# Attention with a fused feed-forward layer on 8 cores: the third chunk's output blocks get a score bank, and the last chunk evicts transposed P ahead of exponentials

## What was changed

In the third chunk a row of L columns is cut at L - 512 and no longer at 512 or 1024. Its second piece then always has 512 columns and fills only `ps[2]`, and output blocks 15 to 30, those worked in that chunk, go to `ps[3]`. They no longer wait for the query normaliser's logarithm, and queries no longer wait for them; output block 15 waits for the last exponential ahead of the third chunk, and the second piece of the last chunk waits for the eviction of block 30. ScalarE evicts these blocks after the first exponential of a half and not ahead of it. In the last chunk ScalarE evicts a batch of transposed P ahead of the exponential of the same step, and not behind it.

```diff
@@ def pieces(u)
-                m = 512 if L <= 1280 else 1024
+                m = L - 512 if L <= 1536 else 1024
                 out += [(r, 0, m), (r, m, L)]
@@ banks of the output blocks
+    def beside_scores(o):
+        return 15 <= o < 31
+
     def o_bank(o):
+        if beside_scores(o):
+            return ps[3]
         if o < 46:
             return ps[6]
@@ scalar_program, for each u
-            if pr == 0 and o_of(n - 1) is not None:
+            if pr == 0 and o_of(n - 1) is not None and not beside_scores(o_of(n - 1)):
                 evict_y1(o_of(n - 1))
             for k, (r, a, b) in enumerate(cut):
...
-                if two and evicts:
+                if (two or u >= 96) and evicts:
                     evict_p(u - 2, k)
                 e.wait_ge(s_max, pc + 1)
                 e.activation(p_in(u)[:, p + a:p + b], scb[pc % 2][:, 0:b - a], AF.Exp,
...
-                if not two and evicts:
+                if not two and u < 96 and evicts:
                     evict_p(u - 2, k)
...
+                if (pr, k) == (0, 0) and o_of(n - 1) is not None and beside_scores(o_of(n - 1)):
+                    evict_y1(o_of(n - 1))
@@ tensor_program, query(n)
-                if o_of(n - 3) is not None:
+                if o_of(n - 3) is not None and not beside_scores(o_of(n - 3)):
                     e.wait_ge(s_y1ev, o_of(n - 3) + 1)
@@ tensor_program, output(o)
-                e.wait_ge(s_qln, min(o + (20 if o < 32 else 22), NN))
+                if o == 15:
+                    e.wait_ge(s_exp, first_piece[64])
+                if not beside_scores(o):
+                    e.wait_ge(s_qln, min(o + (20 if o < 32 else 22), NN))
                 e.wait_ge(s_aT, 32 * (sc + 1))
@@ tensor_program, scores(u, r, a, b, pc)
             if pc >= 2:
                 e.wait_ge(s_exp, pc - 1)
+            if pc == first_piece[96] + 1:
+                e.wait_ge(s_y1ev, 31)
```

## The program it belongs to

```python
def attn(x):                                  # x is layer-normed, [S, 2048]
    q, k = rope(rms_norm(x @ Wq.T), rms_norm(x @ Wk.T))   # 16 and 4 heads of 128
    v = x @ Wv.T
    bias = einsum('bhsr,bhtr->bhst', Rq, Rk)  # rank 32, heads 0..11; heads 0..3 symmetrised
    scores = q @ k.T / sqrt(128) + bias * graph_scale      # heads 12..15 without a bias
    p = softmax(where(causal, scores, min))
    return (p @ v) @ Wo.T

def ffn(x):
    h = gelu(x.astype(float16) @ W0.T + bias0).astype(float16)
    return (h @ W1.T + bias1).astype(float16)

xn = layernorm(x)
out = x + attn(xn) + ffn(xn)
```

## The kernel as it stood

| | before |
|---|---|
| median of 3 runs | 2968.35 us (2966.66 to 2993.25) |
| profiled execution, its time | 2963.67 us |
| profiled execution, span of the slowest core (7) | 2961.6 us |
| spans of the 8 cores | 2935.7 to 2961.6 us |
| busy: PE / VectorE / ScalarE / GpSimd | 93% / 66% / 39% / 23% |
| chain that ended last: PE / ScalarE / DMA / VectorE / issue | 73% / 7% / 7% / 6% / 6% |
| P·V matmuls (L1197) | 140.0 us busy, 48.7 us idle before, 47.6 of it on L974 |
| output block matmuls (L1155) | 243.7 us busy, 37.1 us idle before, 23.1 of it on L933 |
| query matmuls (L1131) | 245.9 us busy, 19.9 us idle before, 19.8 of it on L954 |

### Its profile

The page is one execution under the profiler, slowest core; times in us unless marked ns, Lnnn a source line. Parts: engine busy times, 40 slices in busy tenths (PEclk is TensorE's granted clock), DMA queues, the critical chain, the costliest instruction groups (busy, mean ns, idle before and its releaser), DMA issues.

```text
span 2961.6 us, 48948 instructions; the slowest of 8 cores (2935.7 to 2961.6 us)
## 1 busy us (share of the span) xinstructions
PE 2746.3 (93%) x15152; PEld 1367.2 (46%) x15152; DVE 1960.3 (66%) x3402; ACT 1154.0 (39%) x2090; POOL 682.8 (23%) x966
## 2 busy tenths in 40 slices
PE   4999889988888888789999999999989999999999
PEld 2444445545544555443444444444434444444444
DVE  5644566667676666642777767767777777676776
ACT  4546678877777777742201202112012021120210
POOL 1001112122322222122342131220333412303113
PEclk9999999999999999999999999999999999999999
DMA  9453345543332222248974444445999644444458
GB/s 192 129 118 53 60 67 90 89 79 57 65 65 53 38 49 49 49 79 155 187 137 90 87 89 86 86 86 103 189 175 179 111 90 90 90 87 86 86 104 153
DMA packets 96585, 290.66 MB, mean 98 GB/s; under 512 B 13136, under 2 KB 24400, under 8 KB 93776
## 3 DMA queue, kind: packets, MB, share of 16 engines
q0 software_dynamic: 62688, 219.18, 43.1%
q1 hardware_dynamic: 32064, 68.17, 9.4%
q10 hardware_dynamic: 1584, 0.18, 0.0%
HBM read 467.85 MB, written 29.36 MB: 168 GB/s over the span
## 4 chain that ended last, share of the span: by engine, by line
PE 73%; ACT 7%; DMA 7%; DVE 6%; issue 6%; POOL 0%; SPq 0%; ACTq 0%; DVEq 0%; POOLq 0%
PE ps L1258 23%; PE sc L1258 23%; PE ps L1131 8%; PE ps L1155 5%; PE sc L1092 4%; DMA ex<-y1sp 3%; DVE statS L719 2%; PE sc L1176 2%; PE ps L1197 2%; PE ps L1214 2%; PE sc L1183 2%; DMA xnT<-w 1%; ACT ar L1007 1%; DMA ar<-x 1%; PE sc L1117 1%
## 5 line engine op out<-in xcount | busy, mean ns | idle before, releaser
L1258 PE MATMUL sc<-ar,xnT 128*128 128x512 f16 (+1 forms) x2560 | 566.0, 380 | 11.1 <-DVE ar L791 3.2
L719 DVE TENSOR_REDUCE statS<-sc 128x1 f32<-128x1024 f32 (+7 forms) x384 | 350.1, 912 | 327.6 <-PE sc L1183 247.2
L1258 PE MATMUL ps<-ar,xnT 128*128 128x512 f16 (+1 forms) x2560 | 563.0, 379 | 1.6 <-DMA xnT<-w 1.6
L780 DVE TENSOR_TENSOR xnT<-xnT 128x1024 bf16<-128x1024 bf16 x640 | 466.4, 729 | 66.3 <-DMA xnT<-w 61.9
L1258 PEld LDWEIGHTS sc<-ar,xnT 128*128 128x128 bf16 x2560 | 250.0, 98 | 317.0 <-issue 18.5
L1258 PEld LDWEIGHTS ps<-ar,xnT 128*128 128x128 bf16 x2560 | 250.5, 98 | 303.8 <-issue 2.1
L1155 PE MATMUL ps<-ar 128*128 128x512 bf16 x992 | 243.7, 386 | 37.1 <-ACT tmp L933 23.1
L1351 POOL DMA_DIRECT2D xnT<-w x256 | 138.6, 544 | 585.4 <-PE sc L1258 304.5
L1131 PE MATMUL ps<-xnT,ar 128*128 128x512 f16 x1024 | 245.9, 390 | 19.9 <-ACT tmp L954 19.8
L1007 ACT ACTIVATE ar<-sc,statS 128x768 bf16<-128x768 f32 (+7 forms) x256 | 207.1, 809 | 115.1 <-DVE statS L719 114.9
L1176 PE MATMUL sc<-ar 128*128 128x512 bf16 (+3 forms) x640 | 212.3, 348 | 27.9 <-ACT ar L1007 24.1
(11 more groups left out here) (127 smaller groups left out, 3611.2 us busy)
## 6 DMA issues: line engine op xcount, KB each, us to landing
xnT<-w POOLq DMA_DIRECT2D x256, 512.0 KB, 7.0
ar<-wq POOLq DMA_DIRECT2D x64, 512.0 KB, 5.5
ar<-wo POOLq DMA_DIRECT2D x64, 512.0 KB, 5.7
ar<-x SPq DMA_DIRECT2D x16, 1024.0 KB, 8.7
ar<-xT SPq DMA_DIRECT2D x48, 256.0 KB, 9.6
outT<-ar SPq DMA_DIRECT2D x48, 256.0 KB, 8.1
y1sp<-tmp POOLq DMA_DIRECT2D x64, 128.0 KB, 5.6
ex<-y1sp SPq DMA_DIRECT2D x64, 128.0 KB, 10.2
```

The lines of the kernel that those rows point to most:

```text
L719: e.tensor_reduce(stat(u, 2 * r + (a > 0)), scb[pc % 2][:, 0:b - a], axis=AX.X, op=ALU.max, negate=True).then_inc(s_max, 1)
L780: e.tensor_tensor(wsum(i), wblk(U, x), wblk(U, y), op).then_inc(s_ws, 1)
L1258: mm = e.matmul(corner(U, bank), left[:, k * 128:(k + 1) * 128], x, start=(k == 0 and not adds), stop=(k == 7), skip_group_check=adds)
```

## On the chip

Change in run time: -2.9%.

The changed kernel takes 2886.2 us in the median of 6 runs. The ratio to the kernel before is 0.9711, 95% interval 0.9675 to 0.9748: on 2968 us that is 86 us less (75 to 96). All ratios here compare only runs in which neither half of the chip was slowed down. The profiled executions give spans of 2961.6 us before and 2890.4 us after on their slowest cores, which are core 7 and core 2.

The account below looks back on a forecast made before the run. Attention was taken as paced by TensorE, with idle gaps. From the third chunk 23 us and from the last 31 us make 54 us less, nearly all on the path setting the end: 2968 - 54 = 2914 us, range 2892 to 2942.

Parts of the forecast that it names:

- Which waits would go: Third chunk: output blocks lose 18.9 us of waits and queries 15.4; last chunk: P·V loses 47.6 us.
- nearly all: Third and last chunk: three causes, waits of 18.9, 15.4 and 47.6 us, make nearly all of TensorE's idle time.
- That the eviction fits into ScalarE's idle time: Last chunk: transposes end before the exponential begins, so the eviction fits; P·V need not wait, up to 48 us.
- The strongest case against the change: Last chunk: 96 evictions of 0.90 us delay exponentials, adding 86 us, giving 2987 us; chance 0.04 of over 1% slower.
- How much the third chunk gives back: Third chunk: both waits vanish, 1.35 + 1.03 us for each of 16 heads, 38 us; 60% taken, 23 us.
- The discount: Third chunk: only 60% of 38 us counted, as exponentials that free score banks are the next waits.
- a mere trade of sizes: Third chunk's row pieces only trade sizes: no work removed or added, with as many pieces, matmul columns and evictions.
- How much the last chunk gives back: Last chunk: P·V's wait for evictions of transposed P gives up to 48 us; 65% taken, 31 us.
- The 35% held back: Last chunk: only 65% of 48 us counted, as exponentials that free score banks are the next waits.

## Looking back

### Why the direction was right and the size too small

**The main cause.** TensorE set the pace in both chunks and stood idle in them behind ScalarE. In the third chunk output blocks and queries now have a bank each and do not wait for one another (39.0 us of waits before, none after); in the last chunk the eviction that P·V needs no longer stands behind an exponential (47.6 us before, none after). The change removed 31.3 us of its 46.0 us idle time in the third chunk and 32.4 us of 64.1 in the last chunk. TensorE's busy time for the same matmuls fell as well, by 2.7 and 10.7 us; in the last chunk the granted clock, which fell less often, accounts for part of that. With the third chunk's part alone the kernel had a ratio of 0.9875 (that chunk 276.1 us, 310.1 before), and with the last chunk's part alone 0.9833 (that chunk 329.4 us, 374.2 before). Their product is 0.9710, and the whole change measured 0.9711.

**Which waits would go: right.** The prediction named the output block's wait for the logarithm, the query's wait for the output block's eviction, and P·V's wait for the last eviction of transposed P. None of these three is left in its chunk (22.7, 16.3 and 47.6 us before). They were 86.6 of the two chunks' 110 us of idle time, so "nearly all" was too much said: waits for exponentials and for the square of the query made up most of the rest.

**That the eviction fits into ScalarE's idle time: right.** In a half of the last chunk where the eviction had stood behind an exponential, it now starts 0.65 us after the start of the seven transposes, and the exponential behind it still waits 0.52 us for its maximum. The strongest case against the change, that every exponential would be delayed by its eviction and the time would be 2987 us, did not occur: waits of score matmuls for exponentials rose only from 11.8 to 18.5 us in that chunk, and the kernel took 2886.2 us.

**How much the third chunk gives back: the term that was sized too small.** The prediction took 60% of 38 us, 23 us. The chunk gave 34.0 us. The discount stood for the waits that would come next, exponentials that free score banks. They did come, 10 us where there had been 0.4, but the waits at the sum of squares and the busy time fell as well (by 3.7 and 2.7 us), and the full 39 us of the two named waits vanished. The split, which the prediction took for a mere trade of sizes, very likely has a share of its own: with split and bank alone and both waits put back, the chunk took 300.5 us and not 310.1. In the first half of a head the exponential ahead of the logarithm then had 512 columns in place of 768, and the wait for the logarithm was 6.5 us and not 22.7. With only the wait for the logarithm put back into the changed kernel it took 283.4 us and not 276.0. The remaining 17.1 us belong to the query's wait and the moved eviction together. That independent groups of matmuls should go to different PSUM banks, so that the eviction of one overlaps the next group, is what the Trainium skill says (Perfetto Trace Analysis, section Optimizing Tensor Performance, Matmuls); the chunk's waits agree, 39.0 us of these two with one bank shared and none after the change.

**How much the last chunk gives back: right in idle time, partly by luck, and with no term for busy time.** The prediction took 65% of 48 us, 31 us; the idle time fell by 32.4. The 35% held back stood for exponentials that free score banks. Those waits rose by only 6.7 us; the waits of queries and output blocks for the bank that they still share rose by 9.1, from 2.5 to 11.6, and the prediction had not named them.

The sum counted idle time alone, and busy time in the chunk was 299.4 us and not 310.1. One part of that is the clock. In the 90 us before the chunk's last exponential the granted clock was 0.89 to 0.92 on all eight cores before, and 0.96 to 1.00 after. As TensorE has two levels, 1.2 and 2.4 GHz, a mean of 0.91 says that it ran at 1.2 GHz for 18% of that time. That idle time and clock go together there is shown by a run of the changed kernel with the old order in only the last ten of the chunk's 32 halves: idle time rose by 10.2 us, the clock of that stretch fell to 0.91 and less on all eight cores, and busy time rose by 7.4 us. Over the whole chunk, on the slowest core, the clock stood at 1.2 GHz for about 20 us before and 7 us after. At half speed that costs at most 10.2 and 3.4 us, so by this estimate the clock explains at most 6.8 of the 10.7 us.

The other part comes without the clock. With only the last of ScalarE's three batches moved ahead, the clock was 1.00 over the chunk and TensorE was busy for 303.8 us; with all three moved it was busy for 296.7 us on a core whose clock was 1.00 too. Of the waits that the profile lists the one had 68 and the other 47. In the third chunk, at a clock of 1.00 throughout, busy time goes with the number of listed waits in the same way: 261.4 us with 27 (after), 263.5 with 42 (only the wait for the logarithm put back), 264.1 with 49 (before), 265.3 with 55 (split and bank alone). The ends of matmuls are modelled in the profile, so how a stop's cost is divided between idle and busy time is not sharp; the lengths of the chunks do not depend on it.

What TensorE did ahead of the low clock was a short stop each time. On core 7 before, the clock fell five times in the chunk, each time during a stop of 1.1 to 2.8 us or in the microsecond behind it. The Trainium skill describes such a case (TensorE: Matmul & The Clock Gate, section A second HAM failure mode: psum-queue depth-cycling): short idle times between groups of matmuls that come often enough make the clock change between its levels. This trace agrees in that the clock changed its level five times in 374 us while the stops at P·V were 2.8 us at the longest. Why it fell at some stops and not at others as long is not settled: a stop of 2.81 us that ended at 981.93 had no fall behind it on core 7, nor had most of those of 1.8 us.

**The sum.** 54 us predicted; 11 us more from the third chunk, 10.7 from the last chunk's busy time and 1.4 from its idle time make 77 us for the two chunks. The last exponential starts at 1207.1 us in the median of the eight cores and not at 1286.9, 80 us earlier. The runs say 86 us (75 to 96), and their median of 2886.2 us lies 6 us below the predicted 2892 to 2942 us. What the runs have beyond the 80 us is not explained. The code behind the attention is unchanged; its length on the slowest core was between 1669.6 and 1682.3 us in the eight profiled executions of this study (1673.9 before, 1682.3 after), without an order by kernel.

**Which batch matters.** With only the last of ScalarE's three batches moved ahead, the last chunk took 341.9 us and not 374.2: 72% of what all three brought in a run without the third chunk's part (329.4 us), with P·V's wait down to 2.9 us. The other two batches bring the remaining 12.4 us.

### What to carry to other kernels

Where the pacing engine waits for the eviction of a bank that two unrelated users share, or for an eviction that stands in program order behind an instruction which itself waits, count those waits chunk by chunk and expect most of them back as long as the evicting engine has room; here it went from 71 to 80% busy in the third chunk, where 34 us came back for 39 us of waits, and to 82% in the last, where new waits took back 17 of 50 us. Within a row cut in two, the order of the large and the small piece can move the step behind the last piece: from the start of the last maximum to that step it took 2.04 us with 768 columns last and 1.56 us with 512. If the granted clock is below 1.00 in a stretch where the pacing engine has many short stops, removing the stops can shorten its busy time as well, so price that from the clock in that stretch and not from the mean of the whole run. Some busy time goes with the stops even at full clock, so compare the lengths of stages and not their idle times alone.

### What the runs showed of the hardware that I had not expected

The granted clock fell at stops of 1.1 to 2.8 us. A stretch of 90 us with TensorE busy for 67 to 71 us had a mean clock of 0.89 to 0.92 on eight of eight cores in each of four kernels, while the same length of time without P·V's long stops, 73 to 78 us busy, had 0.96 to 1.00 in each of four others. In the third chunk TensorE was busy for 264 of 310 us, and its clock was 1.00; its stops were 1.7 us at the longest.

TensorE's busy time for the same matmuls was not fixed at a full clock either: 303.8 us with 68 listed waits and 296.7 us with 47 in the last chunk, both at 1.00.
